# Gate and up weights of an expert pair in one transfer

## The diff under test

The host puts the gate and up rows of a pair behind each other, and the kernel loads them as one transfer of 22528 bytes a partition. TensorE waits for it once, ahead of the gate product. Pair 2's part in the third slot is loaded once all output tiles of the dense stage have left it, gate and up alike. In the loop, the load of a pair waits for the up product of three pairs before and for the landing of the gate and up of the pair before; down and rest are issued together once the rest of the pair before has landed.

```diff
@@ -104,13 +104,13 @@
         GU = 2 * KH * I
         WD = 2 * len(IC) * HID
 
-        def slot_of(gate, up, down, rest):
-
-            return gate, up, down, rest
+        def slot_of(gate_up, down, rest):
+
+            return gate_up, down, rest
 
         def ring_slot(t):
             d = 2 * FULL * HID
-            return slot_of(t[:, WD:WD + GU], t[:, WD + GU:WD + 2 * GU], t[:, 0:d], t[:, d:WD])
+            return slot_of(t[:, WD:WD + 2 * GU], t[:, 0:d], t[:, d:WD])
 
         RING = 2 * GU + WD
         ring0 = sb("ring0", [P, RING])
@@ -190,7 +190,7 @@
         wo_at = KI * HID + 3 * KH * HID
         sw_end = KH * SI
         assert 2 * FULL * HID <= KH * HID and sw_end + 2 * HID <= KI * HID
-        third = slot_of(h_mem[:, 0:GU], h_mem[:, GU:2 * GU], wmem[:, wo_at:wo_at + 2 * FULL * HID],
+        third = slot_of(h_mem[:, 0:2 * GU], wmem[:, wo_at:wo_at + 2 * FULL * HID],
                         wmem[:, sw_end:sw_end + 2 * HID])
         wslot = [ring_slot(ring0), ring_slot(ring1), third]
 
@@ -348,8 +348,8 @@
 
         def piece(sp, i, k, pair):
 
-            n = P if k < 3 else I - FULL * P
-            src = (w_gate, w_up, w_down, w_rest)[k][pair * n:pair * n + n, :]
+            n = P if k < 2 else I - FULL * P
+            src = (w_gate_up, w_down, w_rest)[k][pair * n:pair * n + n, :]
             sp.dma_start(wslot[i][k][0:n], src).then_inc(w_in[i][k], 16)
 
         def load_pair(sp, i, pair):
@@ -436,10 +436,8 @@
 
             done(sp, h_mm, TILES - 1)
             sp.dma_start(swg, sw_gate.rearrange("(p c) n -> p c n", p=P)).then_inc(sw_in, 16)
-            piece(sp, 2, 3, 2)
+            piece(sp, 2, 2, 2)
             dense_turn(TILES - 3, False, False)
-            sp.wait_ge(h_out, 16 * (TILES - 2))
-            piece(sp, 2, 0, 2)
             done(sp, qkv_mm, 3 * TILES - 1)
             sp.dma_start(swu, sw_up.rearrange("(p c) n -> p c n", p=P)).then_inc(sw_in, 16)
             for h in range(2):
@@ -449,31 +447,25 @@
                 sp.dma_start(swd[0:SH - n * P, c + n, :], sw_down[a + n * P:a + SH, :]).then_inc(sw_in, 16)
             dense_turn(TILES - 2, False, False)
             done(sp, o_mm, TILES - 1)
-            piece(sp, 2, 2, 2)
+            piece(sp, 2, 1, 2)
             dense_turn(TILES - 1, False, False)
             sp.wait_ge(h_out, 16 * TILES)
-            piece(sp, 2, 1, 2)
+            piece(sp, 2, 0, 2)
             sp.wait_ge(sc, 3)
             sp.dma_start(table[0:TOK, HID:ROW].rearrange("(t p) e -> p t e", p=TILE), logits[:, :, :])\
                 .then_inc(score_out, 16)
             def gate_and_up(pair):
-                done(sp, g_mm, pair - SLOTS)
+                done(sp, u_mm, pair - SLOTS)
                 if pair > SLOTS:
-                    landed(sp, 1, pair - 1)
+                    landed(sp, 0, pair - 1)
                 piece(sp, pair % SLOTS, 0, pair)
-                done(sp, u_mm, pair - SLOTS)
-                if pair > SLOTS + 1:
-                    landed(sp, 2, pair - 2)
-                piece(sp, pair % SLOTS, 1, pair)
 
             def down(pair):
                 done(sp, y_mm, pair - SLOTS)
                 if pair > SLOTS:
-                    landed(sp, 3, pair - 1)
+                    landed(sp, 2, pair - 1)
+                piece(sp, pair % SLOTS, 1, pair)
                 piece(sp, pair % SLOTS, 2, pair)
-                if pair + 1 < EPAIRS:
-                    landed(sp, 0, pair + 1)
-                piece(sp, pair % SLOTS, 3, pair)
 
             gate_and_up(SLOTS)
             for pair in range(SLOTS + 1, EPAIRS):
@@ -1480,12 +1472,12 @@
 
             def gate_up(q, pair):
                 i = q % 2
-                gate, up, _, _ = wslot[pair % SLOTS]
+                weights = wslot[pair % SLOTS][0]
                 done(pe, xg_ev, pair)
                 reusable(pe, h_ok, pair, 1)
-                for b, w, s in ((0, gate, g_mm), (1, up, u_mm)):
-                    w = w.rearrange("p (e c i) -> p e c i", e=2, c=KH)
-                    landed(pe, b, pair)
+                landed(pe, 0, pair)
+                for b, s in ((0, g_mm), (1, u_mm)):
+                    w = weights[:, b * GU:(b + 1) * GU].rearrange("p (e c i) -> p e c i", e=2, c=KH)
                     for c in range(KH):
                         for h in range(2):
                             ins = pe.matmul(bank[b][CAP * h:CAP * h + CAP, 0:I], xgT[i][:, c, CAP * h:CAP * h + CAP],
@@ -1501,9 +1493,9 @@
 
             def down(q, pair):
                 i = q % 2
-                whole = wslot[pair % SLOTS][2].rearrange("p (e c n) -> p e c n", e=2, c=FULL)
-                rest = wslot[pair % SLOTS][3].rearrange("p (e n) -> p e n", e=2)
-                for k in (2, 3):
+                whole = wslot[pair % SLOTS][1].rearrange("p (e c n) -> p e c n", e=2, c=FULL)
+                rest = wslot[pair % SLOTS][2].rearrange("p (e n) -> p e n", e=2)
+                for k in (1, 2):
                     landed(pe, k, pair)
                 done(pe, hT_ev, pair)
                 reusable(pe, y_ev, pair, 1)
@@ -1580,7 +1572,7 @@
 
     def side_by_side(w, c):
         return w.reshape(pairs, 2, P, c, -1).transpose(0, 2, 1, 3, 4).reshape(pairs * P, -1)
-    g['w_gate'], g['w_up'] = side_by_side(gate, gate.shape[1] // P), side_by_side(up, up.shape[1] // P)
+    g['w_gate_up'] = np.concatenate([side_by_side(w, w.shape[1] // P) for w in (gate, up)], axis=1)
     g['w_down'] = down[:, :whole].reshape(pairs, 2, whole // P, P, -1).transpose(0, 3, 1, 2, 4).reshape(pairs * P, -1)
     g['w_rest'] = down[:, whole:].reshape(pairs, 2, inner - whole, -1).transpose(0, 2, 1, 3)\
         .reshape(pairs * (inner - whole), -1)
```

More of the change, by code:

```diff
@@ L39, in build @@
 def build(nc, x, x_cols, w_tok, b_tok, gb1, g2, b2, wq_t, wk_t, wv_t, wo_t, gamma, beta, gate_t,
-          w_gate, w_up, w_down, w_rest, sw_gate, sw_up, sw_down, out):
+          w_gate_up, w_down, w_rest, sw_gate, sw_up, sw_down, out):
     TOK, IN = x.shape
@@ L46, in build @@
     HEADS = HID // D
-    E, I = gate_t.shape[1], w_gate.shape[1] // (2 * KH)
+    E, I = gate_t.shape[1], w_gate_up.shape[1] // (4 * KH)
     IC = [(c * P, min(P, I - c * P)) for c in range(-(-I // P))]
@@ L306, in build @@
         h_out = sem("h_out")
-        PIECES = 4
+        PIECES = 3
         SLOTS = 3
@@ L1556 @@
 _INS = ['x', 'x_cols', 'w_tok', 'b_tok', 'gb1', 'g2', 'b2', 'wq_t', 'wk_t', 'wv_t', 'wo_t', 'gamma', 'beta', 'gate_t',
-        'w_gate', 'w_up', 'w_down', 'w_rest', 'sw_gate', 'sw_up', 'sw_down']
+        'w_gate_up', 'w_down', 'w_rest', 'sw_gate', 'sw_up', 'sw_down']
 def layout(inputs):
```

## What the kernel has to compute

```python
g = jnp.einsum('ech,ehi->eci', buf, w_gate)
u = jnp.einsum('ech,ehi->eci', buf, w_up)
y = jnp.einsum('eci,eih->ech', jax.nn.silu(g) * u, w_down)
out_slots = y[flat_i, slot] * (flat_w * valid)[:, None]
return out_slots.reshape(T, K, H).sum(axis=1)      # and the shared branch is added
```

## The kernel as it stood

| | before |
|---|---|
| median of 3 runs | 764.78 us (749.41 to 766.51) |
| profiled execution, time / span | 760.14 / 758.5 us |
| busy: TensorE / GpSimd | 85% / 18% of the span |
| DMA, 540 to 580 us | share 1.03, 351 GB/s |
| granted TensorE clock, 540 to 580 us | 1.00 |
| gate and up products of pair 1 / of pair 31 start | 316.65 / 710.07 us |

### One profiled run, no edit

How to read it: one execution, slowest core, us unless ns; L and a number is a source line. 1 busy time by engine, 2 the same in 40 slices (tenths; PEclk the granted TensorE clock), 3 DMA queues, 4 the chain that set the end, 5 groups by cost and what they waited for, 6 DMA issues and landing times.

```text
span 758.5 us, 10034 instructions
## 1 busy us (share of the span) xinstructions
PE 643.7 (85%) x3508; PEld 315.1 (42%) x3508; DVE 266.4 (35%) x666; ACT 157.0 (21%) x313; POOL 139.7 (18%) x129
## 2 busy tenths in 40 slices
PE   5888999998997776799999888998988978988930
PEld 1334445445445353345444434444534434534510
DVE  1796576888776656021111111111201201201100
ACT  1023413413423224121121111111111111111100
POOL 1022112102112020222220220221121211211120
PEclk9898999999998889799999999999999999999985
DMA  9891352111023423789999999999999999999846
GB/s 289 250 377 52 106 202 79 27 53 52 26 97 103 147 82 122 240 297 371 373 368 347 345 368 352 329 358 382 357 347 360 361 347 355 353 357 351 282 74 104
DMA packets 36857, 186.65 MB, mean 246 GB/s; under 512 B 5547, under 2 KB 5675, under 8 KB 23891
## 3 DMA queue, kind: packets, MB, share of 16 engines
q1 hardware_dynamic: 26851, 161.99, 58.9%
q0 software_dynamic: 9968, 24.14, 13.9%
HBM read 169.20 MB, written 18.87 MB: 248 GB/s over the span
## 4 chain that ended last, share of the span: by engine, by line
DMA 45%; PE 32%; DVE 11%; issue 5%; ACT 4%; POOL 1%; ACTq 0%; SPq 0%; DVEq 0%; POOLq 0%
DMA ring<-in_w_down 13%; DMA H<-in_w_up 9%; DMA ring<-in_w_gate 9%; PE bank L1225 8%; DMA wmem<-in_w_rest 8%; PE bank L1491 5%; PE bank L1239 5%; PE bank L1359 4%; PE bank L1513 2%; DVE st_h L848 2%; DMA ring<-in_w_up 1%; DMA out<-work,list_out 1%; PE bank L1308 1%; DMA ring<-in_w_rest 1%; PE bank L1324 1%
## 5 line engine op out<-in xcount | busy, mean ns | idle before, releaser
L1491 PE MATMUL bank<-ring,work 128*64 128x352 f32 x704 | 114.5, 474 | 17.2 <-DMA ring<-in_w_up 12.5
L1225 PE MATMUL bank<-wmem,work 128*120 128x512 f32 x256 | 115.0, 604 | 2.5 <-DVE wmem L939 1.8
L570 POOL DMA_INDIRECT out<-work,list_out x32 | 51.0, 1594 | 272.4 <-issue 219.0
L1181 DVE COPY work<-bank 128x256 f32<-128x256 f32 x32 | 13.6, 425 | 238.9 <-PE bank L1499 238.9
L1491 PEld LDWEIGHTS bank<-ring,work 128*64 128x64 f32 x704 | 52.3, 140 | 81.5 <-issue 52.6
L1359 PE MATMUL bank<-wmem,work 128*120 128x352 f32 x256 | 78.7, 460 | 0.0
L526 POOL TENSOR_TENSOR work<-work,seen 120x480 f32<-120x480 f32 x32 | 38.2, 1224 | 186.5 <-ACT work L667 186.5
L1225 PEld LDWEIGHTS bank<-wmem,work 128*120 128x120 f32 x256 | 46.2, 185 | 61.1 <-issue 58.4
L1513 PE MATMUL bank<-ring,work 128*64 128x512 f32 (+1 forms) x264 | 61.6, 600 | 6.5 <-DMA ring<-in_w_rest 3.2
L1491 PE MATMUL bank<-H,work 128*64 128x352 f32 x320 | 50.5, 461 | 10.6 <-DMA H<-in_w_up 8.6
L1359 PEld LDWEIGHTS bank<-wmem,work 128*120 128x120 f32 x256 | 45.5, 183 | 25.3 <-issue 0.3
(11 more groups left out here) (137 smaller groups left out, 647.8 us busy)
## 6 DMA issues: line engine op xcount, KB each, us to landing
ring<-in_w_gate SPq DMA_DIRECT2D x22, 1408.0 KB, 9.4
ring<-in_w_up SPq DMA_DIRECT2D x22, 1408.0 KB, 9.6
ring<-in_w_down SPq DMA_DIRECT2D x22, 1024.0 KB, 12.2
H<-in_w_gate SPq DMA_DIRECT2D x10, 1408.0 KB, 9.9
H<-in_w_up SPq DMA_DIRECT2D x10, 1408.0 KB, 9.8
wmem<-in_w_down SPq DMA_DIRECT2D x10, 1024.0 KB, 12.1
ring<-in_w_rest SPq DMA_DIRECT2D x22, 384.0 KB, 10.2
work<-in_x SPq DMA_DIRECT2D x8, 480.0 KB, 5.9
```

The costliest lines, as they stand in the source:

```text
L570: nc.gpsimd.indirect_dma_start(out=out, out_offset=bass.IndirectOffsetOnAxis(ap=list_out[:, q:q + 1], axis=0), in_=ys[q], in_offset=None, ...
L1225: ins = pe.matmul(b[0:TILE, 0:cols], of[:, c, :], w[:, c, :], start=(c == 0), stop=(c == n - 1))
L1491: ins = pe.matmul(bank[b][CAP * h:CAP * h + CAP, 0:I], xgT[i][:, c, CAP * h:CAP * h + CAP], w[:, h, c, :], start=(c == 0), stop=(c == KH - 1))
```

## A guess before measuring

It took the expert stage to be bound by weight loads, each waiting on the last with DMA full, and other traffic to decide the change. Sum: 764.8 + 23 + 2.6 - 6, about 785 us, range 752 to 822.

## Measured

The changed kernel takes 793.17 us (median of 4 runs, 788.38 to 799.49) against 762.22 us before (4 runs): ratio 1.05, 95% interval 1.0438 to 1.0563. It is slower by about 31 us. The profiled execution took 799.49 us, span 797.9 us, granted TensorE clock 0.917 in the mean (before: 0.954). The two profiled executions differ by 39.4 us and the medians by 31 us, so a loss read from the traces is somewhat larger than its share of the medians.

A forecast was written before the change was run, and what follows sets the result against it.

The forecast's parts named there:

- The other traffic decides: Expert stage: output rows seem to wait for weight rows, now longer; each addition to the output lands 2.5 us later.
- What is kept of it: Expert stage: of 3.1 us a pair, gaps in weight traffic and four result buffers leave 0.8 us, 23 us in all.
- a little slack in front of GpSimd: Serial additions on GpSimd: three pairs and a shared one took 44.2 us, against 39.3 us of the stage's pace.
- Six microseconds taken off: Subtracted from the forecast sum: 6 us for fewer rows and one completion less a pair.
- 2.6 us at the last wait: Last pair that waits for weights: TensorE finds both halves undone where it found one, 2.6 us more.
- the start of the stage hardly moves: Start of the expert stage: almost no change, since the load of pair 3 waited for the up product anyhow.

## Afterwards

### Why the prediction was right

**The main cause.** Making the gate and up rows twice as long (22528 bytes in place of 11264) delays GpSimd's small transfers on the same DMA engines: an addition of results to the output lands in 12.2 us in place of 9.8 us, a gather of tokens in 13.6 us in place of 10.7 us. GpSimd does five additions, one after the other, in four pairs, and so becomes the bound: a round of four pairs takes 62.7 us in place of 55.4. Two runs show it from either end. With the same single transfer cut into rows of 11264 bytes again, and nothing else put back, the additions land in 10.2 us and the kernel takes 767.05 us (1.0042 of before, against 1.05). With the long rows kept and six of the eight shared additions left out, an addition still lands in 12.8 us, but four of them in four pairs take 56.4 us, TensorE no longer waits for gathers, and the kernel takes 770.8 us, 22.4 us less; the same left out of the kernel before gives 3.8 us. What keeps these last two kernels 13.5 us apart stays open.

**The other traffic decides: right.** The forecast was that an addition would land 2.5 us later; it was 2.4 us. It came from the difference between an addition among weights (9.8 us) and one alone (4.9 us), spread over an engine's eight output rows, 0.6 us each and about the time of one gate row (0.51 us). Its own figures, eight rows at 0.51 us of which two thirds double, come to 2.7 us; either is near. The trend holds, the picture of exactly one weight row for each output row does not: with rows of 5632 bytes the landing fell to 9.3 us alone. The Trainium skill has a mechanism for it: "DMA: Bandwidth & Descriptors", section "Queues, rings and completion order", states that each DMA engine round-robins between the queue rows it has work for, a whole packet at a time. The landing times of 12.2, 10.2 and 9.3 us with falling row length agree with that as far as they go; how the engine orders packets within an addition no trace here shows.

**What is kept of it: too small.** 2.5 us times five additions in four pairs is 3.1 us a pair, and 0.8 us was expected to remain, 23 us in all. It was 14.35 us a pair against 13.1, so 1.23 us and 37.0 us over 30 pairs, in two traces that differ by more than the medians do (39.4 and 31 us). No row stood behind the 0.8 us. The forecast also saw a little slack in front of GpSimd, from 44.2 us for four additions against 39.3 us for three pairs at the mean pace. There was none: from 405 to 682 us a round of five additions already took 55.4 us, 13.85 us a pair, and in most steps GpSimd started an addition as soon as the last had landed. In the changed kernel a round took 62.7 us, 1.8 us a pair more. The recovery was there (2.4 us times 5/4 would be 3.0 us a pair), since in stretches where the weights pause an addition lands much faster (5.50 us at 537 us, where TensorE had waited and SyncE issued the next load of gate and up only at 539.81 us), but it was smaller than assumed. How the loss reaches TensorE was not named in the prediction: it is the gathers, queued on GpSimd behind the additions, for which TensorE waits 48.9 us in place of none.

**Six microseconds taken off: wrong.** The sum took off 6 us for fewer rows and one completion less a pair. No run shows such a saving. Between the changed kernel and the kernel before, both with six additions left out, it is 9722 packets in place of 13193 for 105.2 MB, and 84.6% in place of 83.0% of the engines' time, 5.4 us more in 340 us. In the place of the saving stands a small loss. "Perfetto Trace Analysis" of the Trainium skill, section "DMA Optimizations", says that larger DMA sizes saturate HBM better and takes its examples from 2 to 8 KB. Here transfers that went from 1408 to 2816 KB, with rows from 11 to 22 KB, gained nothing (with the six additions left out, 353 GB/s in the kernel before and 349 GB/s in the changed one, from 340 to 680 us).

**2.6 us at the last wait: not seen.** At the last pair whose weights TensorE waits for, it was to have both products, gate and up, still to do, where before it had one. In the trace it has been waiting for gathers, not weights, and the last pairs run as before: 47.2 us from the products of pair 31 to the end, 48.4 us before. That the start of the stage hardly moves was right: the 3.6 us there are nearly all (3.2 us) older than the stage.

**The sum.** 785 us were forecast and 793.17 us measured: 20 us more than before were expected, and it was 31 us. The direction and the mechanism held; the largest term was 14 us too small in the traces, and the terms of 6 us and of 2.6 us do not show. That the total came within 8 us is in part luck, as the share that would be left of the delay was a guess. The longer rows brought no gain where the additions cost less, either: with six of them left out the changed kernel took 770.8 us, the kernel before 757.31 us.

### What to carry to other kernels

A transfer is not alone on its DMA engines. In these runs the rows of the weight stream set how late small additions landed (12.2 us beside rows of 22528 bytes, 10.2 us beside 11264, 9.3 us beside 5632), so look for a serial chain of small transfers before making the rows of a large one longer. Such a chain is seen in advance where an engine with little busy time (GpSimd, 18%) starts one transfer as soon as the last has landed, at the pace of the stage: here five in a round of 55.4 us, which is four pairs. Transfers can be joined to save completions without joining rows: one transfer in 256 rows kept the additions at 10.2 us. Here that gained no time (767.05 us, and 761.09 us before).

### What was not expected of the hardware

Rows of 22528 bytes took slightly more of the DMA engines' time for the same bytes than rows of 11264 (84.6% and 83.0% for 105.2 MB, in the two kernels with six shared additions left out). Rows of 5632 bytes took nearly as much, 83.0% for 103.7 MB, so this does not follow the length of the rows alone. Additions beside rows of 5632 bytes still took 9.3 us, against 4.7 us alone. While TensorE waited 14.14 us for a gather, its granted clock fell from 1.00 (2.4 GHz) in the ten microseconds before to 0.50 (1.2 GHz) in the window from 520 to 530 us, and the four transposes that followed the wait took 1.11 us in place of 0.60. By 530 to 540 us it was back at 0.92. The waits thus cost TensorE some speed behind them as well: over the stage its same multiplications were busy for 11.5 us more, of the 37.0 us, at a mean granted clock of 0.93 in place of 1.00.
